# Moving two TensorE filler steps from behind the seventh layer-1 score to ahead of the first values

**Profiler page.** How to read it: one execution, slowest core, us unless ns; L and a number is a source line. 1 busy time by engine, 2 the same in 40 slices (tenths; PEclk the granted TensorE clock), 3 DMA queues, 4 the chain that set the end, 5 groups by cost and what they waited for, 6 DMA issues and landing times.

```text
span 217.6 us, 4486 instructions; the slowest of 8 cores (215.0 to 217.6 us)
## 1 busy us (share of the span) xinstructions
PE 188.1 (86%) x1711; PEld 152.6 (70%) x1711; DVE 143.3 (66%) x440; ACT 112.2 (52%) x256; POOL 67.6 (31%) x91
## 2 busy tenths in 40 slices
PE   7687597599859999999999999999999598787864
PEld 5573564367535678999998999999998256354652
DVE  0235689968794378975357684759445769875874
ACT  2013754378117662235432334263787468889583
POOL 8801599703526600117301010000000551334300
PEclk9999589999996999999999999999999789999995
DMA  5999303101510500001200000000000000000001
GB/s 91 291 308 357 136 2 96 53 0 48 146 29 22 148 0 0 5 0 27 72 0 3 0 3 2 2 3 0 3 0 0 0 3 0 3 0 5 2 0 48
DMA packets 4853, 10.37 MB, mean 48 GB/s; under 512 B 608, under 2 KB 2016, under 8 KB 4704
## 3 DMA queue, kind: packets, MB, share of 16 engines
q1 hardware_dynamic: 4832, 10.09, 15.6%
HBM read 9.83 MB, written 0.26 MB: 46 GB/s over the span
## 4 chain that ended last, share of the span: by engine, by line
PE 63%; DVE 19%; ACT 7%; DMA 4%; issue 3%; SPq 2%; POOL 1%; ACTq 0%; DVEq 0%
PE bank L977 13%; PE bank L954 7%; PE bank L955 7%; PE bank L956 7%; DMA x_in<-in_L_attn_x 4%; DVE negmax L1297 4%; PE bank L718 4%; PE bank L846 3%; DVE probs L1458 3%; PE bank L795 2%; PE bank L738 2%; PE bank L863 2%; PE bank L849 1%; PE bank L799 1%; ACT w_down L603 1%
## 5 line engine op out<-in xcount | busy, mean ns | idle before, releaser
L669 ACT ACTIVATE silu_g<-bank 128x256 f32<-128x256 f32 x64 | 24.5, 386 | 41.8 <-PE bank L956 38.9
L954 PE MATMUL bank<-tt_hi,gu_hi 128*128 128x256 f32 x128 | 39.4, 308 | 0.6 <-DVE hidden L1412 0.5
L1412 DVE TENSOR_TENSOR hidden<-silu_g,bank 128x256 f32<-128x256 f32 x64 | 26.0, 417 | 20.7 <-ACT silu_g L669 20.4
L955 PE MATMUL bank<-tt_lo,gu_hi 128*128 128x256 f32 x128 | 35.8, 279 | 0.0
L956 PE MATMUL bank<-tt_hi,gu_lo 128*128 128x256 f32 x128 | 35.7, 279 | 0.0
L977 PE MATMUL bank<-w_down,hidden 128*128 128x128 f32 x256 | 34.4, 276 | 0.2
L977 PEld LDWEIGHTS bank<-w_down,hidden 128*128 128x128 f32 x256 | 31.3, 191 | 0.8 <-issue 0.5
L451 POOL TENSOR_SCALAR_AFFINE_SELECT probs<-probs 128x256 f32<-128x256 f32 (+1 forms) x24 | 13.1, 553 | 59.1 <-DVE probs L1458 59.1
L504 POOL TENSOR_TENSOR gu_lo<-ratio,gu_hi 128x512 fp32r<-128x512 f32 x16 | 20.2, 1277 | 24.6 <-ACT gu_hi L676 24.4
L954 PEld LDWEIGHTS bank<-tt_hi,gu_hi 128*128 128x128 f32 x128 | 24.2, 189 | 1.8 <-issue 1.2
L955 PEld LDWEIGHTS bank<-tt_lo,gu_hi 128*128 128x128 f32 x128 | 24.2, 189 | 0.2
(11 more groups left out here) (261 smaller groups left out, 393.0 us busy)
## 6 DMA issues: line engine op xcount, KB each, us to landing
ratio<-in_gu SPq DMA_DIRECT2D x16, 256.0 KB, 2.7
w_down<-in_L_ffn_down_proj SPq DMA_DIRECT2D x1, 2048.0 KB, 18.0
probs<-in_wd SPq DMA_DIRECT2D x3, 512.0 KB, 7.6
late<-in_late SPq DMA_DIRECT2D x1, 679.5 KB, 11.5
ratio<-in_wmod_b SPq DMA_DIRECT2D x1, 640.0 KB, 13.1
x_in<-in_L_attn_x SPq DMA_DIRECT2D x2, 128.0 KB, 8.0
out<-x_a SPq DMA_DIRECT2D x2, 128.0 KB, 1.9
ratio<-in_wmod_a SPq DMA_DIRECT2D x1, 128.0 KB, 6.2
```

The costliest lines, as they stand in the source:

```text
L669: act.activation(silu_g[:, c % 2, :], GU[i][c % len(GU[i])][:, 0:T], ACT.Silu).then_inc(silu_done.of(i), 1)
L954: pe.matmul(dst, gu_hi[:, n, c, :], tt_hi[i][:, :], start=True, stop=False, skip_group_check=True)
L955: pe.matmul(dst, gu_hi[:, n, c, :], tt_lo[i][:, :], start=False, stop=False, skip_group_check=True)
L1412: dve.tensor_tensor(hidden[:, (i * NCH + c) % HIDDEN, :], silu_g[:, c % 2, :], GU[i][c % len(GU[i])][:, T:2 * T], ALU.mult).then_inc(hidde ...
```

**Timings so far.**

| | us |
|---|---|
| time, median of 3 runs | 221.33 (219.15 to 221.49) |
| profiled execution, its own time | 219.35 |
| its span, slowest core (core 3) | 217.6 |
| spans of the 8 cores | 215.0 to 217.6 |
| TensorE busy | 188.1 (86%) |
| VectorE busy | 143.3 (66%) |
| ScalarE busy | 112.2 (52%) |
| GpSimd busy | 67.6 (31%) |

**Task.**

```python
x = x + gb * _L0_ffn_ref(h, ...)            # 8 experts, silu(g) * u, down
...
h = _layernorm(x, axis=-1) * (1 + ca) + sa
# _L1_attn_ref
qkv = (x @ w_qkv.T).reshape(B, T, 3, H, D)
...
scores = jnp.einsum('bhtd,bhsd->bhts', q, k) * scale
...
scores = jnp.where(causal[None, None], NEG, scores)
num = 0.5 * (1.0 + scores * jax.lax.rsqrt(1.0 + scores * scores))
probs = num / (jnp.sum(num, axis=-1, keepdims=True) + eps)
out = jnp.einsum('bhts,bhsd->bhtd', probs, v)
...
x = x + ga * out_projected
```

**Patch.** In TensorE's order, two of the five F steps that stood around C's steps 15 and 16 change places. C15 is batch 0's first group of values, C16 its seventh score, D2 batch 1's turn. Before, the order was three F, C15, C16, two F, D2, C17, F, D3; after, it is five F, C15, C16, D2, C17, F, D3. No instruction is added or taken away.

```diff
 TENSOR_ORDER = (
...
-    "KKKKKKKCKKCKCKKCKKKKKKKCKKKCCKKKKKWCCKKKKCKKKKKKKKKFFFCCFFDCFDDCCCCFFFFDDDDCCDDDCDCCDDDDDCDDDCDDDCDD"
+    "KKKKKKKCKKCKCKKCKKKKKKKCKKKCCKKKKKWCCKKKKCKKKKKKKKKFFFFFCCDCFDDCCCCFFFFDDDDCCDDDCDCCDDDDDCDDDCDDDCDD"
```

**Predicted.** It took the kernel to be bound by a chain that changes engines, not TensorE's throughput. Minus 1.44 us at batch 1's turn, plus up to 0.3 us, left about 1.2 us gained: 220.1 us, range 218.3 to 221.8.

**Outcome.** Run time went down by 0.55%.

The change made the kernel faster by about half a per cent: 219.14 us against 220.21 us, medians of 20 runs each, ratio 0.9945 with a 95% interval of 0.9919 to 0.9971, which is 1.2 us of 220.21. The profiled execution took 219.77 us, with a span of 218.0 us on its slowest core, core 5, and spans of 214.2 to 218.0 us. These spans differ by up to 3.8 us because cores reach layer 1 at different times (the filler begins at 165.22 to 169.24 us), so the two executions are compared by distances from the filler's start.

What follows compares the result with a forecast made beforehand.

Steps and rivals of the forecast that it cites:

- The time, 220.1 us forecast: Whole kernel after the change: 220.1 us expected, range 218.3 to 221.8; within 1% was given a chance of 0.66.
- So filler alone delayed batch 1: At batch 1's turn: eight filler products held TensorE until 175.03 us, though the operand was normalized at 173.59; 1.44 us.
- The values still start near 171.6 and the score ends near 173.5 even at the low clock.: Batch 0's first values and seventh score: moving eight products ahead, into the idle, would leave these times in place.
- The sum: Minus 1.44 us at batch 1's turn, plus up to 0.3 us at its qkv product; about 1.2 us reaches the end.
- The correction for a qkv product that begins before the clock is back: Batch 1's qkv product, 1.56 us at full clock, may now start at low clock: plus up to 0.3 us, an estimate.
- A shorter idle may save the clock altogether, but then the normalized operand still bounds the gain at 1.44 us.: Idle ahead of batch 0's values: shortening it may avoid the clock's fall, with the gain still at most 1.44 us.
- The idle that is left ahead of the values, 1.4 us forecast: Ahead of batch 0's values: eight products take about 1.04 us of the 2.43 us idle, leaving some 1.4 us.
- The way to the other side: After the score: without filler, clock stays 0.50 longer, qkv product doubles (plus 1.56 us), copies come later; 222.5 us; slower chance 0.10.

**Why the prediction had the time right and its main step wrong.**

The main cause of the measured gain of 1.2 us is TensorE's clock. With 8 filler products (their result is read by nobody) ahead of batch 0's first layer-1 values TensorE idled 2.43 us on every core and its granted clock fell from 1.00 to 0.50; with 16 it idled 1.56 us, and six of eight cores kept 1.00 through this stage. With the 8 products added ahead and none taken from behind the seventh score, the kernel was faster by 0.49% (0.9951, interval 0.9913 to 0.9989), as much as with the change (0.9945). With the 8 products only taken from behind the score, it stayed at 0.9987 (0.9942 to 1.0031).

These intervals overlap; the profiled executions part the two. From the first filler product to a core's last instruction took a mean of 50.00 us before, 48.94 with the change, 48.86 with the products only added and 50.16 with them only deleted. Within the change it took 48.4 to 48.9 us on the six cores that kept the clock, and 49.8 and 50.2 on the two that lost it, as on the cores before (49.5 to 50.3).

Point by point:

- **The time, 220.1 us forecast.** 219.14 us was measured. The forecast set out from 221.33 us for the kernel before, the median of 3 runs; over 20 runs that kernel took 220.21. The forecast gain was 1.2 us, and 1.2 us was measured, with an interval of 0.6 to 1.8 us. That the two agree so closely is luck, since the terms of the forecast did not come out as they stood. To the end of the product with the qkv weights, to which the forecast's terms reach, the mean gain was 0.85 us.
- **"So filler alone delayed batch 1", 1.44 us.** This was the time from the normalization of the operand of batch 1's turn (its transposition) to the turn's start, charged to the eight products in front of it. This step failed. The filler delayed the turn only because the clock was low. Before, on core 3, the clock was at 0.50 from about 171.8 us on, and the values, the score and the eight products went from 171.59 to 175.24 us (173.32 + 1.92), 3.65 us. At full clock, in the kernel with 8 added ahead and 8 kept behind, the same work went from 170.90 to 172.96 us (171.92 + 1.04), 2.06 us, and the turn began 0.15 us after its operand. The obstacle of 1.44 us was a price of the clock, read as a price of the order.
- **"The values still start near 171.6 and the score ends near 173.5 even at the low clock."** The sum went by a case in which the clock falls as before. Relative to the filler's start the values did begin as before (4.25 us after it), but at full clock on all eight cores: 0.64 us for the first eight of them, instead of 0.97 on core 3 before.
- **The correction for a qkv product that begins before the clock is back, up to 0.3 us.** This term was mis-sized for the case it was meant for. With the clock low and nothing behind the score the product took 2.05 to 2.77 us on seven of eight cores instead of 1.56, and it began 8.04 us after the filler's start instead of 7.60 with the change, so that the correction ate the whole gain: the product ended 10.41 us after the filler's start, against 10.27 before. With the change it averaged 1.82 us, 0.25 more than before, but for another reason: two of eight cores had kept the clock through the values and lost it about 1 us ahead of this product (2.50 and 2.69 us). That 0.25 lies within the forecast's 0.3 is luck.
- **"A shorter idle may save the clock altogether, but then the normalized operand still bounds the gain at 1.44 us."** This aside was what happened. Six of eight cores kept the clock. The turn waited for its operand on all eight; it began 0.15 us after it, against a mean of 1.20 before. To the end of the qkv product the eight cores won a mean of 0.85 us (10.27 to 9.42), and 1.19 where the clock held (9.08).
- **The idle that is left ahead of the values, 1.4 us forecast.** 1.56 us was measured. The forecast took off the whole duration of a row of eight products, 1.04 us, but a row of 16 took 1.91, so eight more cost 0.87 us.
- **The way to the other side, 222.5 us.** It had the clock stay at 0.50 longer without the filler behind the score, and the qkv product double. With those products simply deleted the clock was back later than before on most cores (at 9.3 to 11.8 us after the filler's start on seven of eight, against 7.2 to 9.0), and the product took up to 2.77 us; but this cost the gain and nothing clear of it (50.16 us to the last instruction, against 50.00). With the change two cores lost the clock late, and the time was not longer. The 222.5 us does not follow from its one price either: 221.33 - 1.44 + 1.56 = 221.45, and the rest stood for later copies without a price.

The two moments that the sum subtracted, the turn's start and the end of its operand's normalization, 175.03 and 173.59 us, were read rightly. What they did not say was which of two causes made the first one late, the order or the clock, and both forecast nearly the same time for this change. The trace had a hint: on core 7 of the kernel before the clock was still 1.00 through the values and the score and fell only at 172 us; there the turn began 0.47 us after its operand, with the same eight products in front.

```profile
171.00:172.00 1.00, 1.00 (x20) 0.56 (x13) 0.00 (x0) 0.04 (x1) 0.84 (x2) 1.00 0.00 0
172.00:173.00 1.00, 1.00 (x8) 0.70 (x6) 0.87 (x3) 0.55 (x1) 0.09 (x1) 0.51 0.00 0
```

The Trainium skill, page "TensorE: Matmul & The Clock Gate", section "What's actually happening", says that "the default state is throttled, and activity releases the throttle". The runs agree: eight added products whose result nobody reads kept the clock at 1.00 through this stage on all eight cores, and gave 0.49%. The products behind the score had a part in the clock too. With 16 ahead, two of eight cores lost it when none stood behind, and none when eight did (nor did any with 24 ahead and none behind); with 8 ahead and none behind, three cores got it back only 10.6 to 11.8 us after the filler's start, where 9.0 was the latest before.

**What to carry to other kernels.**

When an instruction is late behind work on its own engine and the granted clock in that stretch is 0.50, recompute the delay with the same rows at full clock before calling the order the cause; here 0.15 us was left of 1.44. Here the filler belonged ahead of the idle that cost the clock, and it fitted there for nothing, since another engine ended that idle at the same moment (4.25 us after the filler's start in every kernel). Filler behind it could be kept while it ended before the next operand was ready (8 products did, 16 made the turn 0.63 us later). To tell the two effects of moving an instruction apart, delete it in the old place in one kernel, and add it in the new place while keeping it in the old one in another. Deleting filler is itself a change to the clock, so look at the granted clock in that kernel before judging the order by it.

**What the runs showed of the hardware.**

The idle of 2.43 us came with a fall of the clock on all eight cores before the change, but not at the same point. On four of them the clock fell in the idle itself, 0.2 to 0.4 us before the values began; on two it fell within the values; on cores 2 and 7 the first eight values ran at full clock (0.64 us) and it fell at or after the score. After the change the clock stayed at 1.00 through an idle of 1.56 us and, on cores 2 and 4, fell 1.5 and 1.7 us after the values had ended, when TensorE was at work again, on the turn and the score behind it, after a wait of 1.28 us. A fall thus need not stand next to the idle that goes before it. The same program on eight cores of one chip thus had one product at 1.56, 2.50 and 2.69 us in one execution. The Trainium skill says on the page "TensorE: Matmul & The Clock Gate", section "What's actually happening", that the number of products at the low clock varies from run to run of one kernel; these cores agree, and here it varies between cores as well. So the gain of such a change is a mean over cores, and the trace of one core can show the whole of it or none.
